# The eighth chunk's key turn and key copy left out of each head's linear attention

## The chip, the cores and the metric

The kernel runs on one core of a Trainium2 chip. The time is device microseconds of that core for one execution; the number before is the median of three runs.

## What is computed

A residual layer of two parts over 1024 tokens of width 512. The first part is linear attention with decay, over 32 heads of width 128. The reference scans it in blocks; each block reads the state left by the blocks ahead of it and then adds its own keys to it:

```python
def step(kv, blk):
    cq, ck, cv = blk
    scores = jnp.einsum('bhnd,bhmd->bhnm', cq, ck) * diag_decay
    intra = jnp.einsum('bhnm,bhmd->bhnd', scores, cv)
    inter = jnp.einsum('bhnd,bhde->bhne', cq * q_decay, kv)
    kv_next = kv * block_decay + jnp.einsum('bhnd,bhne->bhde', ck * k_decay, cv)
    return (kv_next, intra + inter)
kv0 = jnp.zeros((b, h, d, d), hidden_states.dtype)
_, out_blocks = jax.lax.scan(step, kv0, (qb, kb, vb))
...
xf = xf * jax.lax.rsqrt(jnp.mean(xf * xf, axis=-1, keepdims=True) + EPS)
normed = norm_w * xf.astype(attn.dtype)
gate = jax.nn.sigmoid(hidden_states @ gate_w.T)
return gate * normed @ out_w.T
```

The state that the last block leaves is thrown away. The second part is a mixture of 8 experts of which each token takes the two with the highest logits.

## The kernel before

**Heads and phases.** The 1024 tokens are eight tiles of 128. The kernel scans each head in eight chunks of 128 tokens (s = 0 to 7), where the reference has blocks of 32. Phase g does two things at once: it attends head g-1 (`attend`) and projects head g (`project`). So each of the eight steps of a phase holds a chunk of attention for one head and an eighth of the projection of the next. Phases 0 to 3 are written out, phases 4 to 31 are a loop over pairs, and what is left of phase 32 is the last head, in a piece of its own (`last_scores`, `last_state`). Even phases also compute the values of two heads (`ps_vo<-wl,xh`, 256 columns a matmul); odd phases from 3 on carry two finished heads through the output weights (`ps_vo<-wl,gh`, 512 columns).

**One chunk.** `scores(s)` on PE (TensorE) issues two things. A turn (L977) puts the chunk's keys `kT` with tokens on partitions into `ps_t`; then the product of keys and queries (L979) goes to `ps_s`. ACT (ScalarE) copies `ps_t` to `kn` times the key decay (L532); DVE (VectorE) multiplies `ps_s` by the mask into `pm` (L751). Between these and their use PE runs nine projection matmuls of 512 columns (L952 to L954; each fp32 product is made of three of them). Then, for s below `KVN` = 7, PE multiplies `kn` by the values into `ps_kv` (L1016) and DVE adds that to the state `kv` (L769, and L766 for chunk 0). All eight chunks then do `ps_o<-pm,v` (L1021) and, but for chunk 0, `ps_o<-qdT,kv` (L1026). Plain fp32 products are two passes, and so two records, on PE; the turn is one.

So the eighth chunk (s = 7) has no state product, but its keys are turned and copied all the same.

**Order and waits.** Each engine runs its own written order. Semaphores tie them together: `t_done` counts turns, `kn_ready` copies of `kn`, `s_done` and `pm_ready` score products and masked scores, and `kv_ready` states. They count through all heads, so a wait names a number such as eight (or, for states, seven) times the head plus the chunk. `kn`, `pm`, `ps_t` and `ps_s` are single buffers, but for chunks 1 and 3 of the last head, which use other places (`chunk_buffers`).

**Behind the heads** comes a tail: the rest of the output products, the two norms, the routing, a scatter of the rows to their experts (`slots_at`), the loads of the expert weights (`weh`, `wel`), and 23 expert tiles, each of which adds its rows to the output by a DMA from the POOL queue (`out<-relu,rows`, `out<-sq,rows`).

Of the kernel before, what the change touches and what calls it, by code (L numbers as in the profile page):

```python
# [18 lines left out]
HEADS, HD = 32, 128  # L19
# [58 lines left out]
def need(eng, semaphore, value):  # L78

    if not isinstance(value, int) or value > 0:  # L80
        eng.wait_ge(semaphore, value)


def layer(nc, x, weights, experts, head_consts, w_gate, b_gate, b_exp, route_consts, out):
    with ExitStack() as ctx:
# [405 lines left out]
        def _(act):  # L491
# [16 lines left out]
            def phase(g):  # L508
                attend, project, goes_out, before = g.flags()
                j = g.half  # L510
                prev = 1 - j

                def squares(head, k):

                    act.wait_ge(o_done, g.times(2, 2 * head + k + 1))
                    need(act, sq_added, g.times(2, 2 * head + k - 1))
                    nc.scalar.activation(sq[k][:, :], ps_o[k][:, :], ACT.Square).then_inc(sq_ready, 1)  # L517

                def gated_hi(head, k):

                    m = (j + head) % 2
                    act.wait_ge(gt_ready, g.times(2, 2 * head + k + 1))
                    nc.scalar.activation(gh[m][:, k * HALF:(k + 1) * HALF], gt[k][:, :], ACT.Copy,
                                         scale=cst[m][:, NW:NW + 1]).then_inc(gh_ready, 1)

                for s in range(TILES):
                    if attend:
                        if s == 0:
                            act.wait_ge(cst_in[prev], g.pair(16, 16 * j))
                        act.wait_ge(t_done, g.times(TILES, s + 1 - TILES))  # L530
                        pst, _, kn, _ = chunk_buffers(project, s)
                        nc.scalar.activation(kn[:, :], pst[:, 0:HD], ACT.Copy,  # L532
                                             scale=cst[prev][:, KD:KD + 1]).then_inc(kn_ready, 1)
                    if project and j == 0 and s >= 1:
                        act.wait_ge(v_done, g.pair(TILES, s))
                        nc.scalar.activation(v[:, s - 1, :], ps_vo[:, 0:2 * HD], ACT.Silu).then_inc(v_ready, 1)
                    if g.reg is None and g.base == 0 and s == 2:
                        for t in range(G1, TILES):
                            x_hi(t)
                    if before and s == 0:  # L540
                        squares(-2, 1)
                    if before and s == 1:
                        if j == 0:
                            need(act, y_done, g.pair(TILES, -TILES))
                        gated_hi(-2, 1)
                    if attend and s == 4:
                        squares(-1, 0)
                    if attend and s == 5:
                        if goes_out:
                            act.wait_ge(y_done, g.pair(TILES, 4 - TILES))  # L550
                        gated_hi(-1, 0)
                    if project:
                        for b, (what, th) in enumerate(ORDER):
                            if (HC * b + HC - 1) // PIECES != s:
                                continue
                            act.wait_ge(proj_done, g.times(BANKS, b + 1))
                            if what == "g" and before:
                                act.wait_ge(gt_ready, g.times(2, -2))
                            dst = {"q": qT, "k": kT, "g": gT}[what][j][:, th * HALF:(th + 1) * HALF]
                            src = ps_proj[b % 2][:, :]  # L560
                            if what == "g":
                                nc.scalar.activation(dst, src, ACT.Tanh, scale=0.5).then_inc(proj_ready, 1)
                            else:
                                nc.scalar.activation(dst, src, ACT.Silu).then_inc(proj_ready, 1)  # L564
                    if project and s == 5:
                        act.wait_ge(piece_in, g.times(16, 16))
                        nc.scalar.activation(piece_hi[:, :], piece[:, :], ACT.Copy).then_inc(piece_hi_ready, 1)
                    if g.reg is None and g.base == HEADS and s == 0:
                        act.wait_ge(raw_in[1], 16 * WLAST)
                        nc.scalar.activation(wh[1][:, :, V0:], raw[1][:, :, V0:], ACT.Copy).then_inc(w_hi[1], 1)  # L570
                    elif s % 2 == 0 and (g.reg is not None or g.base + 1 < HEADS):

                        if s == 0:
                            act.wait_ge(raw_in[prev], g.pair(16, 16 + 16 * j))
                            if j == 1:
                                act.wait_ge(v_done, g.pair(TILES, TILES))
                            elif before:
                                act.wait_ge(proj_done, g.times(BANKS))
                                need(act, y_done, g.pair(TILES, -TILES))
                        w_hi_chunk(prev, s // 2)  # L580
                if project and j == 0:
                    act.wait_ge(v_done, g.pair(TILES, TILES))
                    nc.scalar.activation(v[:, TILES - 1, :], ps_vo[:, 0:2 * HD], ACT.Silu).then_inc(v_ready, 1)
# [365 lines left out]
        def _(pe):  # L949
# [16 lines left out]
            def phase(g):  # L966
# [4 lines left out]
                def scores(s):  # L971

                    pst, pss = chunk_buffers(True, s)[0:2]
                    cols = slice(s * P, (s + 1) * P)
                    used = s - TILES
                    need(pe, kn_ready, g.times(TILES, used))
                    nc.tensor.transpose(pst[:, 0:HD], kT[prev][:, cols], ident[:, :]).then_inc(t_done, 1)  # L977
                    need(pe, pm_ready, g.times(TILES, used))
                    nc.tensor.matmul(pss[:, 0:P], kT[prev][:, cols], qT[prev][:, cols],  # L979
                                     start=True, stop=True).then_inc(s_done, 1)  # L980

                for s in range(TILES):
# [26 lines left out]
                    if attend:  # L1009
                        vs = v[:, s, prev * HD:(prev + 1) * HD]  # L1010
                        if s < KVN:
                            pe.wait_ge(kn_ready, g.times(TILES, s + 1 - TILES))
                            need(pe, kv_ready, g.times(KVN, s - KVN))
                            if s == 1 and j == 1:
                                pe.wait_ge(v_ready, g.pair(TILES, TILES))
                            nc.tensor.matmul(ps_kv[:, 0:HD], kn[:, :], vs, start=True, stop=True).then_inc(kv_done, 1)  # L1016
# [51 lines left out]
            def last_scores(s):  # L1068

                pst, pss = chunk_buffers(False, s)[0:2]  # L1070
                if s in (0, 4):
                    pe.wait_ge(proj_ready, BANKS * (HEADS - 1) + 2 + s // 2)
                if s == 1:
                    pe.wait_ge(proj_ready, BANKS * HEADS)
                cols = slice(s * P, (s + 1) * P)
                earlier = TAIL + (0, 0, 1, 2, 3, 5, 6, 7)[s]
                pe.wait_ge(kn_ready, earlier)
                nc.tensor.transpose(pst[:, 0:HD], kT[1][:, cols], ident[:, :]).then_inc(t_done, 1)
                pe.wait_ge(pm_ready, earlier)
                nc.tensor.matmul(pss[:, 0:P], kT[1][:, cols], qT[1][:, cols], start=True, stop=True).then_inc(s_done, 1)  # L1080

            def last_state(s):

                kn, pm = chunk_buffers(False, s)[2:4]
                vs = v[:, s, HD:2 * HD]
                pe.wait_ge(kn_ready, TAIL + s + 1)
                if s < KVN:
                    need(pe, kv_ready, KVN * (HEADS - 1) + s)
                    nc.tensor.matmul(ps_kv[:, 0:HD], kn[:, :], vs, start=True, stop=True).then_inc(kv_done, 1)
                o = ps_o[s // 4][:, (s % 4) * P:(s % 4 + 1) * P]  # L1090
# [12 lines left out]
            def base_tile(t):  # L1103

                if t == 0:
                    pe.wait_ge(y_added, PAIRED)
                if t == 1:
                    pe.wait_ge(kn_ready, TAIL + 4)
                if t == 2:
                    pe.wait_ge(pm_ready, TAIL + 4)  # L1110
                if t >= 3:
                    pe.wait_ge(x2_ready, t - 2)
                nc.tensor.matmul(ps_y[t % 3][:, :], ident[:, :], yacc[:, t, 0:HID], start=True, stop=False)
# [58 lines left out]
            def place(t):  # L1172

                m = t // G2
                if t == 0:
                    pe.wait_ge(bits_ready, 3)
                    pe.wait_ge(kn_ready, TILES * HEADS)
                if m >= 1:
                    pe.wait_ge(slot_ready, m)
                pe.wait_ge(sel_ready, m + 1)  # L1180
# [186 lines left out]
```

## Time and profile before

| | |
|---|---|
| median of 3 runs | 1312.49 us |
| the runs | 1314.14, 1310.2, 1312.49 us |
| the profiled execution | 1313.22 us |
| its span in the trace | 1311.4 us |
| PE busy | 1251.5 us, 95% |
| DVE, ACT, POOL busy | 509.3, 459.7, 292.5 us |

The profiled execution took 1.8 us more than its span; that is what lies around the span. The heads fill the span up to about 1152 us. The rest, some 160 us, is the tail. A matmul's start is recorded, its end is modelled, and matmuls overlap; so what one costs in a full stream is read from the distance between starts, not from its duration.

### The profile page before, as it was taken

The numbers are of one execution on the slowest core, as the hardware profiler recorded it, in microseconds if no ns is written. First come the engines' busy times: TensorE is split into PE (matmuls) and PEld (weight loads), VectorE is DVE, ScalarE is ACT, GpSimd is POOL, SyncE is SP. The second block draws the span as 40 slices with busy tenths as digits, with TensorE's granted clock in tenths as the row PEclk, the third lists the DMA queues.
The fourth block names the chain that finished last, engine by engine and source line by source line (L and its number), as shares of the span: only waits on it lengthen the run. The fifth ranks groups of instructions, "written<-read, shape, count | busy, mean of one in ns | idle before, by whom it ended". The sixth has DMA issues, their size and how long they took to land.

```text
span 1311.4 us, 22019 instructions
## 1 busy us (share of the span) xinstructions
PE 1251.5 (95%) x7356; PEld 1091.3 (83%) x7356; DVE 509.3 (39%) x1075; ACT 459.7 (35%) x954; POOL 292.5 (22%) x226
## 2 busy tenths in 40 slices
PE   5999999999999999999999999999999999983995
PEld 4888888989898888888888989888888888763774
DVE  6233334343434333333434343433333343474332
ACT  3343333333333333333333333333333333341322
POOL 3221122122122211211211212222121122124243
PEclk9999999999999999999999999999999999995898
DMA  8222221122222222222112222222222211499576
GB/s 283 85 85 85 85 71 60 61 79 84 84 84 84 84 68 84 84 84 80 60 58 70 84 84 84 84 84 76 76 84 84 84 60 63 147 388 310 114 138 108
DMA packets 53933, 132.98 MB, mean 101 GB/s; under 512 B 6608, under 2 KB 10832, under 8 KB 49424
## 3 DMA queue, kind: packets, MB, share of 16 engines
q1 hardware_dynamic: 49200, 122.09, 28.5%
q0 software_dynamic: 4704, 10.52, 4.4%
q8 instruction: 16, 0.26, 0.1%
q14 instruction: 13, 0.11, 0.0%
HBM read 84.44 MB, written 48.15 MB: 101 GB/s over the span
## 4 chain that ended last, share of the span: by engine, by line
PE 88%; DMA 4%; DVE 3%; issue 2%; ACT 1%; POOLq 1%; POOL 0%; SPq 0%; DVEq 0%; ACTq 0%
PE ps_proj L952 14%; PE ps_proj L954 14%; PE ps_proj L953 14%; PE ps_vo L952 9%; PE ps_vo L954 9%; PE ps_vo L953 9%; PE ps_s L979 4%; PE ps_o L1021 4%; PE ps_o L1026 4%; PE ps_kv L1016 4%; PE ps_t L977 2%; DMA out<-relu,rows 2%; DMA out<-sq,rows 2%; POOLq L467 1%; DMA raw<-weights 1%
## 5 line engine op out<-in xcount | busy, mean ns | idle before, releaser
L952 PE MATMUL ps_proj<-xl,wh 128*128 128x512 f32 x768 | 324.2, 422 | 1.9 <-DVE xl L709 1.9
L954 PE MATMUL ps_proj<-xh,wl 128*128 128x512 f32 x768 | 302.7, 394 | 0.0
L953 PE MATMUL ps_proj<-xh,wh 128*128 128x512 f32 x768 | 300.3, 391 | 0.0
L532 ACT ACTIVATE kn<-ps_t,cst 128x128 f32<-128x128 f32 x254 | 93.6, 368 | 501.3 <-PE ps_t L977 494.6
L751 DVE TENSOR_TENSOR pm<-ps_s,cst 128x128 f32<-128x128 f32 x254 | 74.0, 291 | 355.2 <-PE ps_s L979 354.7
L431 POOL TENSOR_TENSOR qdT<-qT,cst 128x512 f32<-128x512 f32 x64 | 97.7, 1527 | 396.0 <-ACT qT L564 208.5
L954 PEld LDWEIGHTS ps_proj<-xh,wl 128*128 128x128 f32 x768 | 144.5, 188 | 33.9
L952 PEld LDWEIGHTS ps_proj<-xl,wh 128*128 128x128 f32 x768 | 145.6, 190 | 24.0 <-DVE xl L709 2.8
L953 PEld LDWEIGHTS ps_proj<-xh,wh 128*128 128x128 f32 x768 | 145.8, 190 | 22.7
L419 POOL TENSOR_TENSOR sqacc<-sqacc,sq 128x512 f32<-128x512 f32 x64 | 82.8, 1294 | 366.0 <-ACT sq L517 366.0
L952 PE MATMUL ps_vo<-wl,xh 128*128 128x256 f32 x512 | 154.7, 302 | 0.0
L769 DVE SCALAR_TENSOR_TENSOR kv<-kv,cst,ps_kv 128x128 f32<-128x128 f32 x192 | 66.6, 347 | 222.2 <-PE ps_kv L1016 220.5
L954 PE MATMUL ps_vo<-wh,xl 128*128 128x256 f32 x512 | 145.1, 283 | 0.0
L953 PE MATMUL ps_vo<-wh,xh 128*128 128x256 f32 x512 | 144.7, 283 | 0.0
L714 DVE TENSOR_TENSOR wl<-raw,wh 128x640 fp32r<-128x640 f32 x128 | 122.6, 958 | 13.2 <-ACT wh L506 13.2
L952 PE MATMUL ps_vo<-wl,gh 128*128 128x512 f32 x246 | 107.9, 439 | 0.0
L953 PEld LDWEIGHTS ps_vo<-wh,xh 128*128 128x128 f32 x512 | 98.0, 191 | 0.4
L952 PEld LDWEIGHTS ps_vo<-wl,xh 128*128 128x128 f32 x512 | 97.8, 191 | 0.4
L954 PE MATMUL ps_vo<-wh,gl 128*128 128x512 f32 x246 | 97.7, 397 | 0.0
L954 PEld LDWEIGHTS ps_vo<-wh,xl 128*128 128x128 f32 x512 | 97.6, 191 | 0.0
L506 ACT ACTIVATE wh<-raw 128x640 fp32r<-128x640 f32 x132 | 97.0, 736 | 0.0
L953 PE MATMUL ps_vo<-wh,gh 128*128 128x512 f32 x246 | 96.2, 391 | 0.0
(175 smaller groups left out, 1909.0 us busy)
## 6 DMA issues: line engine op xcount, KB each, us to landing
raw<-weights SPq DMA_DIRECT2D x34, 1280.0 KB, 6.9
slots_at<-blank SPq DMA_DIRECT2D x64, 258.0 KB, 7.2
piece<-experts SPq DMA_DIRECT2D x32, 256.0 KB, 2.8
pieces_hi<-piece_hi SPq DMA_DIRECT2D x32, 256.0 KB, 2.0
pieces_lo<-piece_lo SPq DMA_DIRECT2D x32, 256.0 KB, 2.0
weh<-pieces_hi SPq DMA_DIRECT2D x8, 1024.0 KB, 13.2
wel<-pieces_lo SPq DMA_DIRECT2D x8, 1024.0 KB, 14.5
rows<-slots_at SPq DMA_DIRECT2D x23, 258.0 KB, 3.8
```

The costliest lines, as they stand in the source:

```text
L419: nc.gpsimd.tensor_tensor(sqacc[:, cols], sqacc[:, cols], sq[k][:, :], ALU.add).then_inc(sq_added, 1)
L431: nc.gpsimd.tensor_tensor(qdT[j][:, cols].rearrange("p (c i) -> p c i", i=P), qT[j][:, cols].rearrange("p (c i) -> p c i", i=P), cst[j][:, ...
L506: nc.scalar.activation(wh[j][:, c, 0:cols], raw[j][:, c, 0:cols], ACT.Copy).then_inc(w_hi[j], 1)
L532: nc.scalar.activation(kn[:, :], pst[:, 0:HD], ACT.Copy, scale=cst[prev][:, KD:KD + 1]).then_inc(kn_ready, 1)
L714: nc.vector.tensor_tensor(wl[j][:, c, 0:cols], raw[j][:, c, 0:cols], wh[j][:, c, 0:cols].bitcast(F32), ALU.subtract).then_inc(w_lo[j], 1)
L751: nc.vector.tensor_tensor(pm[:, :], pss[:, 0:P], cst[prev][:, MASK:MASK + P], ALU.mult).then_inc(pm_ready, 1)
L769: nc.vector.scalar_tensor_tensor(kv[(s + 1) % 2][:, :], kv[s % 2][:, :], cst[prev][:, BD:BD + 1], ps_kv[:, 0:HD], ALU.mult, ALU.add).then_ ...
L952: nc.tensor.matmul(ps, stat[0], mov[1], start=first, stop=False)
L953: nc.tensor.matmul(ps, stat[0], mov[0], start=False, stop=False)
L954: return nc.tensor.matmul(ps, stat[1], mov[0], start=False, stop=last)
L979: nc.tensor.matmul(pss[:, 0:P], kT[prev][:, cols], qT[prev][:, cols], start=True, stop=True).then_inc(s_done, 1)
L1016: nc.tensor.matmul(ps_kv[:, 0:HD], kn[:, :], vs, start=True, stop=True).then_inc(kv_done, 1)
```

## The change

For s = 7 the turn on PE and the copy on ACT are not issued, in the phases and in the last head. `t_done` and `kn_ready` then count seven a head, and every wait on them has its number changed to match. The waits on `pm_ready` keep their counts. In the last head the wait on `kn_ready` ahead of chunk 7's products goes as well.

```diff
                         if s == 0:
                             act.wait_ge(cst_in[prev], g.pair(16, 16 * j))
-                        act.wait_ge(t_done, g.times(TILES, s + 1 - TILES))
-                        pst, _, kn, _ = chunk_buffers(project, s)
-                        nc.scalar.activation(kn[:, :], pst[:, 0:HD], ACT.Copy,
-                                             scale=cst[prev][:, KD:KD + 1]).then_inc(kn_ready, 1)
+                        if s < KVN:
+                            act.wait_ge(t_done, g.times(KVN, s + 1 - KVN))
+                            pst, _, kn, _ = chunk_buffers(project, s)
+                            nc.scalar.activation(kn[:, :], pst[:, 0:HD], ACT.Copy,
+                                                 scale=cst[prev][:, KD:KD + 1]).then_inc(kn_ready, 1)
...
-                    used = s - TILES
-                    need(pe, kn_ready, g.times(TILES, used))
-                    nc.tensor.transpose(pst[:, 0:HD], kT[prev][:, cols], ident[:, :]).then_inc(t_done, 1)
-                    need(pe, pm_ready, g.times(TILES, used))
+                    if s < KVN:
+                        need(pe, kn_ready, g.times(KVN, s - KVN))
+                        nc.tensor.transpose(pst[:, 0:HD], kT[prev][:, cols], ident[:, :]).then_inc(t_done, 1)
+                    need(pe, pm_ready, g.times(TILES, s - TILES))
...
                         if s < KVN:
-                            pe.wait_ge(kn_ready, g.times(TILES, s + 1 - TILES))
+                            pe.wait_ge(kn_ready, g.times(KVN, s + 1 - KVN))
...
-                earlier = TAIL + (0, 0, 1, 2, 3, 5, 6, 7)[s]
-                pe.wait_ge(kn_ready, earlier)
-                nc.tensor.transpose(pst[:, 0:HD], kT[1][:, cols], ident[:, :]).then_inc(t_done, 1)
-                pe.wait_ge(pm_ready, earlier)
+                earlier = (0, 0, 1, 2, 3, 5, 6, 7)[s]
+                if s < KVN:
+                    pe.wait_ge(kn_ready, KVN * (HEADS - 1) + earlier)
+                    nc.tensor.transpose(pst[:, 0:HD], kT[1][:, cols], ident[:, :]).then_inc(t_done, 1)
+                pe.wait_ge(pm_ready, TAIL + earlier)
...
-                pe.wait_ge(kn_ready, TAIL + s + 1)
                 if s < KVN:
+                    pe.wait_ge(kn_ready, KVN * (HEADS - 1) + s + 1)
                     need(pe, kv_ready, KVN * (HEADS - 1) + s)
```

Two more waits behind this (`TAIL + 4` in `base_tile`, `TILES * HEADS` in `place`) are renumbered in the same way.

On PE, chunk 7 of the loop's second phase stands so before, with the semaphores that each row waits for:

```order
L953 MATMUL ps_vo<-wh,gh 128x512
L954 MATMUL ps_vo<-wh,gl 128x512
L977 MATMUL ps_t<-ident,kT 128x128 [waits kn_ready]
L979 MATMUL ps_s<-qT,kT 128x128 [waits pm_ready]
L952 MATMUL ps_proj<-xl,wh 128x512
```

and so in the changed kernel, whose lines are numbered one higher here:

```order
L954 MATMUL ps_vo<-wh,gh 128x512
L955 MATMUL ps_vo<-wh,gl 128x512
L980 MATMUL ps_s<-qT,kT 128x128 [waits pm_ready]
L953 MATMUL ps_proj<-xl,wh 128x512
L954 MATMUL ps_proj<-xh,wh 128x512
```

The turn and its wait are gone, and the score product stands right behind the output products. On ACT the last copies to `gT`, at the end of that phase, stand so before:

```order
L506 ACTIVATE wh<-raw 128x640
L530 REGISTER_ALU
L532 ACTIVATE kn<-ps_t,cst 128x128 [waits t_done]
L556 REGISTER_ALU
L562 ACTIVATE gT<-ps_proj 128x512 [waits gt_ready,proj_done]
```

and in the changed kernel:

```order
L557 REGISTER_ALU
L563 ACTIVATE gT<-ps_proj 128x512 [waits gt_ready,proj_done]
L506 ACTIVATE wh<-raw 128x640
L557 REGISTER_ALU
L563 ACTIVATE gT<-ps_proj 128x512 [waits gt_ready,proj_done]
```

The copy and the register instruction that made its wait's number are gone; what follows is the same.

## Rows read from the trace of the kernel before

**Rows 1.** The page: span, then busy time, share and instructions of PE.

```profile
span 1311.4 us, 22019 instructions
...
PE 1251.5 (95%) x7356; PEld 1091.3 (83%) x7356; DVE 509.3 (39%) x1075; ACT 459.7 (35%) x954; POOL 292.5 (22%) x226
```

**Rows 2.** Windows of 50 us: busy us of each engine, granted clock, DMA share, GB/s.

```profile
core 0: us, PE busy (x) PEld busy (x) DVE busy (x) ACT busy (x) POOL busy (x), PEclk, DMA share, GB/s
...
600.00:650.00 50.00, 50.00 (x283) 43.06 (x282) 19.24 (x40) 18.12 (x38) 8.25 (x6) 1.00 0.18 59
...
1150.00:1200.00 50.00, 37.84 (x234) 31.97 (x232) 36.37 (x127) 17.64 (x31) 19.47 (x19) 0.78 1.05 365
```

**Rows 3.** Timeline, PE and PEld, chunk 7 of an even phase: start, duration, engine, line.

```profile
603.84 0.28 PE L953 MATMUL ps_vo<-wh,xh 128*128 128x256 f32 x1
...
603.96 0.29 PE L954 MATMUL ps_vo<-wh,xl 128*128 128x256 f32 x1
603.98 0.14 PEld L977 LDWEIGHTS ps_t<-ident,kT 128*128 128x128 f32 x1
604.09 0.27 PE L977 MATMUL ps_t<-ident,kT 128*128 128x128 f32 x1
604.09 0.30 PEld L979 LDWEIGHTS ps_s<-qT,kT 128*128 128x128 f32 x2
604.19 0.39 PE L979 MATMUL ps_s<-qT,kT 128*128 128x128 f32 x2
...
604.33 0.47 PE L952 MATMUL ps_proj<-xl,wh 128*128 128x512 f32 x1
...
604.65 0.39 PE L953 MATMUL ps_proj<-xh,wh 128*128 128x512 f32 x1
...
604.88 0.40 PE L954 MATMUL ps_proj<-xh,wl 128*128 128x512 f32 x1
```

**Rows 4.** Timeline, PE, chunk 7 of phase 31, an odd one.

```profile
1135.63 0.27 PE L977 MATMUL ps_t<-ident,kT 128*128 128x128 f32 x1
1135.73 0.39 PE L979 MATMUL ps_s<-qT,kT 128*128 128x128 f32 x2
```

**Rows 5.** PE's groups by line and shape: the turns, with their count, busy us, mean ns.

```profile
L977 PE MATMUL ps_t<-ident,kT 128*128 128x128 f32 x248 | 67.2, 271 | 0.0
...
L1078 PE MATMUL ps_t<-ident,kT 128*128 128x128 f32 x6 | 1.6, 272 | 0.0
...
L1078 PE MATMUL ps_proj<-ident,kT 128*128 128x128 f32 x2 | 0.5, 272 | 0.0
```

**Rows 6.** The page's group of the copies to kn on ACT, with the idle time ahead.

```profile
L532 ACT ACTIVATE kn<-ps_t,cst 128x128 f32<-128x128 f32 x254 | 93.6, 368 | 501.3 <-PE ps_t L977 494.6
```

**Rows 7.** Timeline, ACT, the same chunk 7 as Rows 3.

```profile
604.39 0.37 ACT L532 ACTIVATE kn<-ps_t,cst 128x128 f32<-128x128 f32 x1 [1.68 <-PE ps_t L977]
604.66 0.38 ACT L536 ACTIVATE v<-ps_vo 128x256 f32<-128x256 f32 x1
...
606.70 0.60 ACT L562 ACTIVATE gT<-ps_proj 128x512 f32<-128x512 f32 x1 [1.66 <-PE ps_proj L954]
```

**Rows 8.** Timeline, PE and ACT, chunk 7 of the last head.

```profile
1151.59 0.27 PE L1078 MATMUL ps_t<-ident,kT 128*128 128x128 f32 x1
...
1151.90 0.37 ACT L532 ACTIVATE kn<-ps_t,cst 128x128 f32<-128x128 f32 x1 [1.49 <-PE ps_t L1078]
1151.92 1.02 PE L1113 MATMUL ps_proj<-yacc,ident 128*128 128x512 f32 x2
...
1152.78 0.38 PE L1094 MATMUL ps_o<-pm,v 128*128 128x128 f32 x2
```

**Rows 9.** The DMA queue's waits: the one ahead of the weh loads.

```profile
SPq L347 <- PE ps_proj L954: 2.0, 1, 2.0
```

**Rows 10.** Timeline, PE, in the tail: two neighbours at 1.2 GHz, two at 2.4 GHz.

```profile
1218.86 0.63 PE L952 MATMUL ps_vo<-wel,gxh 128*128 x1
1219.29 0.63 PE L953 MATMUL ps_vo<-weh,gxh 128*128 x1
...
1222.40 0.40 PE L953 MATMUL ps_proj<-weh,gxh 128*128 x1
1222.63 0.39 PE L954 MATMUL ps_proj<-weh,gxl 128*128 x1
```

More of the change, by code:

```diff
@@ L1107, in base_tile @@
                 if t == 1:
-                    pe.wait_ge(kn_ready, TAIL + 4)
+                    pe.wait_ge(kn_ready, KVN * (HEADS - 1) + 4)
                 if t == 2:
@@ L1176, in place @@
                     pe.wait_ge(bits_ready, 3)
-                    pe.wait_ge(kn_ready, TILES * HEADS)
+                    pe.wait_ge(kn_ready, KVN * HEADS)
                 if m >= 1:
```

## The prediction

> **What bounds the kernel now.** I read the page first [rows 1]: PE is busy for 1251.5 of 1311.4 us, and no other engine reaches 40%. A mean over stages does not say where a saving counts, so the windows come next [rows 2]. In the middle of the heads PE is busy for all 50 of 50 us at a granted clock of 1.00 (2.4 GHz), while ACT works 18.12 us and the DMA engines 18% of the time. There the stream of matmuls alone sets the pace. In the tail (the second window) PE falls to 37.84 of 50 us, the mean clock to 0.78 and the DMA share is full; that stage is bound by chains through several engines. What matters for this change is the head stage: the edit sits in chunk 7 of each head, and its PE part is on the path wherever PE has no idle time.
>
> Busy time is the wrong price there. The turns' group says 271 ns each and no idle time ahead of any [rows 5], but neighbouring records overlap. What a turn takes out of a full stream is the distance from its start to the start of what follows.
>
> **Part 1, the turn on PE.** In chunk 7 of an even phase the turn starts at 604.09 and the first pass of the score product at 604.19 [rows 3]; in an odd phase it is 1135.63 and 1135.73 [rows 4]. The rows are rounded to 0.01 us, so a slot is 0.10 us, or a little more. The chain around it narrows that: from L954 at 603.96 to L952 at 604.33 are 0.37 us, which hold the slot of the last 256-column product (0.12 us, from 603.84 to 603.96), then the turn and the two passes of L979. The two passes are recorded as 0.39 us with a single one of 0.27 to 0.28, so they start 0.11 us apart. I take 0.108 us for a turn, between 0.10 and 0.11.
>
> What sets that slot? Three 128-column passes in a row start some 0.11 us apart, while the 512-column ones start 0.23 us apart (604.65 to 604.88, [rows 3]); by their columns alone the small ones would take a quarter of that, 0.058 us. The weight loads tell why: the load of L977 begins at 603.98, the next at 604.09 [rows 3], again 0.11 us apart. So the loads pace the small passes. With the turn gone its weight load goes too, and the load for L979 can begin where L977's did, at 603.98, under the running L954. The score product then starts at about 604.09 instead of 604.19, and all behind it moves up by one slot. Nothing that L979 needs is late: it waits on `pm_ready` of chunk 6, made a whole step earlier.
>
> There are 248 + 6 + 2 = 256 turns [rows 5], eight a head, and 32 go. Of these 31 lie in phases 1 to 31, where PE has no idle time: 31 x 0.108 = 3.35 us. The last is that of the last head [rows 8]. There PE goes from the turn at 1151.59 through L1080 to L1113 and to L1094 at 1152.78, with no wait in it, so it adds 0.11 us. Sum 3.46 us; with 0.10 and 0.11 us a slot, 3.2 and 3.5 us. In even phases the step from L954 to the turn is 0.13 us (603.96 to 604.09) against 0.12 between the 256-column products; if that 0.01 goes as well, it is 0.15 us more over the 15 even phases that attend a head. I keep it as an end, 3.7 us with the slot at 0.11, since the row rounds.
>
> A rule of the Trainium skill bears on the size. "TensorE: Matmul & The Clock Gate", section "Back-to-back issue gap", gives an isolated gap of columns / 2.4 + 2.5 ns, 56 ns for 128 columns, and about 81 ns for each matmul in a stream of load and matmul pairs. The same page's section on LDWEIGHTS gives columns / 1.2, 107 ns for 128. By the first the 32 turns would be an estimated 1.8 us, by the second 2.6 us, by the third 3.4 us; the distances in rows 3 and 4 side with the third.
>
> **Part 2, the copy on ACT.** 32 copies of 368 ns [rows 6] are 11.8 us of ACT work. All of it lies beside PE. ACT waits 494.6 us in all for turns [rows 6], and in the chunk looked at it works 0.37 us on the copy, then copies the values, and again waits 1.66 us for PE's projection before `gT` [rows 7]. PE waits for neither of them in the heads: its groups have no idle time there. The values' copy moves up by 0.3 us or so, into slack. So the gain from ACT is 0. It would only be more if PE stood still for ACT, which no row of the heads shows. In the last head PE's chunk 7 products waited on `kn_ready` too; the copy ended at 1152.27 and PE came to L1094 at 1152.78 [rows 8], so this wait held nothing. Its partner, the masked scores, is made within the same 0.86 us of L1113, and both move up together.
>
> **Part 3, the renumbered waits.** For chunk 0 of the next head the turn now waits for the copy of chunk 6, one step older, and so earlier. The buffer `kn` is overwritten only after a turn that stands behind the state product of chunk 6 on PE. One instruction fewer reads each buffer, none more. In the loop some register instructions change places around the state product; they are PE's sequencer's work, which ran beside the same kinds of instruction before without a gap between matmuls. Price 0; if one of them showed in each of the 31 phases as 0.03 us, the size of the rounding that the rows allow, it would take 0.9 us off the gain. That is the low end: 2.5 us.
>
> **Part 4, does the tail pass it on?** The loads of the expert weights are released by PE: the queue's last wait ahead of `weh` is for the last projection product [rows 9]. What the tail waits for thus starts earlier with PE, and no date in it is fixed from the start of the kernel. The whole tail should move up by the 3.46 us. What can differ is the clock, granted 0.78 in the window from 1150 us [rows 2]. At 1.2 GHz a 512-column product takes a slot of 0.43 us, at 2.4 GHz 0.23 us [rows 10], so each one more or less on the lower level is 0.20 us if PE is on the path there. Ten of them are 2 us, about the spread of the three runs shown, 1310.2 to 1314.14 us. This is spread and not a shift.
>
> **The sum.** Against the profiled execution, 1313.22 - 3.46 = 1309.8 us (span 1311.4 - 3.46 = 1307.9 us). It ran 0.7 us above the median of 1312.49 us, so for a median the forecast is 1312.49 - 3.46 = 1309.0 us, 0.26% less.
>
> **The rivals.**
> *The weight load was hidden (chance 0.08).* If the stream can close up to what the columns take, the turn costs 0.058 us and the gain is 32 x 0.058 = 1.9 us: 1310.6 us. For it speaks that loads overlap matmuls everywhere; against it the 0.11 us distances in a row [rows 3].
> *The turn costs more than its slot (chance 0.05).* If it drains the array, or the ACT copies delayed something that PE stood behind, the price goes towards the recorded 271 ns: 32 x 0.271 = 8.7 us, 1303.8 us. Against it stands that the slot behind the turn is as short as any [rows 3, 4].
> *The tail takes it back and more (chance 0.05), slower than before.* The mechanism is the clock in the tail. PE comes to the norm and routing stage 3.5 us earlier in the chip's time, its idle stretches fall otherwise, and the clock is granted at 1.2 GHz for longer. Each 512-column product more there costs 0.20 us [rows 10]; from 18 on the gain is gone, and from 37 on (7.4 us) the kernel is slower than before by over 0.3%, say 1317 us. For it speaks the 0.78 of that window, against it that the tail's own sequence is unchanged and that its expert stage waits on DMA more than on PE.
> *The change does nothing on the path (chance 0.02).* The order of the changed kernel shows the turns gone, so only a wait that fills the slot could do this: 1312.5 us.
>
> **How the numbers follow.** The forecast has the other 0.80. A difference of 0.3% is 3.9 us, about what a measurement of this kernel can tell from no change, and the forecast lies just inside, at 3.46 us. With medians that scatter by about 1 us, a bit over a third of the forecast's 0.80 falls beyond 3.9 us: 0.29. With the 0.05 of the dear turn and a share of luck in the tail that is 0.35 for faster. Slower by over 0.3% is 0.05. The other 0.60 is within 0.3%. The range goes from 1306.4 us (3.7 us of gain and 2.4 us of scatter) to 1311.8 us (the low end of 2.5 us and 1.8 us of scatter), which takes in the hidden load too.
>
> **What would show it.** PE's groups: the turn at x217 in the phases and 7 in the last head, 32 fewer. In chunk 7 the score product should start 0.12 us behind the last 256-column product and 0.23 us behind the last 512-column one; a longer distance is the hidden-load rival. The phases up to the last head should end 3.35 us earlier, and the tail should be as long as before to within 2 us. ACT should have 11.8 us less of busy time and PE still no idle time in the heads. I would be wrong if idle time of PE appears between chunk 7 and the next head, or if the tail's windows show another clock and another length.

## The result, and the profile after

| | before | changed |
|---|---|---|
| median | 1311.95 us (12 runs) | 1308.73 us (12 runs) |
| ratio to before | | 0.9968, 95% interval 0.9961 to 0.9976 |
| profiled execution, its span | 1313.22, 1311.4 us | 1306.82, 1305.0 us |

One of the twelve executions of the changed kernel took 2531.96 us, for a reason that stays open; the median has it in, the ratio leaves it out, and the median of the other eleven is 1308.37 us.

The medians differ by 3.2 us, without that execution by 3.6 us; the ratio says 4.2 us, with 3.1 to 5.1 us as its interval. The forecast of 1309.0 us lies 0.3 us from the median, and its gain of 3.46 us inside the interval. By the ratio the change is faster by 0.32%, by the medians by 0.25%; the interval, 0.24 to 0.39%, holds values on both sides of 0.3%.

The page of the changed kernel, against [rows 1, 6]:

```profile
span 1305.0 us, 22020 instructions
...
PE 1245.7 (95%) x7324; PEld 1087.5 (83%) x7324; DVE 509.4 (39%) x1075; ACT 449.8 (34%) x922; POOL 292.3 (22%) x226
...
L533 ACT ACTIVATE kn<-ps_t,cst 128x128 f32<-128x128 f32 x222 | 81.8, 368 | 450.8 <-PE ps_t L978 445.2
```

PE and ACT each have 32 instructions fewer. ACT's busy time fell by 9.9 us and not by the 11.8 us that 32 x 368 ns make: a copy's record overlaps the next one by some 0.1 us ([rows 7]: the copy ends at 604.76, the next begins at 604.66), and busy time counts that once.

Chunk 7 of an even and of an odd phase in the changed kernel, PE and its weight loads, against [rows 3, 4]:

```profile
601.05 0.28 PE L954 MATMUL ps_vo<-wh,xh 128*128 128x256 f32 x1
...
601.17 0.28 PE L955 MATMUL ps_vo<-wh,xl 128*128 128x256 f32 x1
601.17 0.31 PEld L980 LDWEIGHTS ps_s<-qT,kT 128*128 128x128 f32 x2
601.29 0.39 PE L980 MATMUL ps_s<-qT,kT 128*128 128x128 f32 x2
...
636.24 0.39 PE L955 MATMUL ps_vo<-wh,gl 128*128 128x512 f32 x1
636.24 0.42 PEld L980 LDWEIGHTS ps_s<-qT,kT 128*128 128x128 f32 x2
636.47 0.38 PE L980 MATMUL ps_s<-qT,kT 128*128 128x128 f32 x2
```

The score product's load now begins with the product ahead of it, and its first pass follows that product by 0.12 and 0.23 us, one slot of a 256-column and of a 512-column product. The turn's slot has closed.

Where the 6.4 us between the two spans lie is read from the starts of two groups: the score products of the heads in the loop and the phases, and the turns of the expert rows in the tail. The view of one line gives them (count, shortest, median and longest ns, first and last start). Before, and changed:

```profile
L979 PE MATMUL ps_s<-qT,kT x496: 273/275/275, 52.5 to 1135.8; 128*128 128x128 f32 x166
...
L1203 PE MATMUL ps_o<-ident,rows x92: 270/272/447, 1213.3 to 1294.7; 128*128 128x128 f32 x92
```

```profile
L980 PE MATMUL ps_s<-qT,kT x496: 271/275/275, 51.2 to 1131.4; 128*128 128x128 f32 x166
...
L1205 PE MATMUL ps_o<-ident,rows x92: 270/272/447, 1209.0 to 1287.8; 128*128 128x128 f32 x92
```

| stretch | before | changed | difference |
|---|---|---|---|
| up to the first score product | 52.5 | 51.2 | 1.3 |
| first to last score product of 31 heads | 1083.3 | 1080.2 | 3.1 |
| on to the first expert rows | 77.5 | 77.6 | -0.1 |
| first to last turn of expert rows | 81.4 | 78.8 | 2.6 |
| the rest | 16.7 | 17.2 | -0.5 |

Only the second row is the change; the experiments show that it is the same in every execution. (The last head, which has one turn less too, is in the third row.) The others move by a microsecond or two from one execution to the next, as they do below between kernels whose code there is the same. The profiled execution of the changed kernel was its fastest, so its 6.4 us overstate the gain.

### The profile page after: what moved, and what is told of

Its sections match the earlier page's. It is cut to its first block, busy times and chain, and to the rows that moved or that the text cites. A ratio compares the mean times of both kernels' runs of the same rounds, so it can differ in the third digit from the quotient of the medians.

```text
span 1305.0 us, 22020 instructions
## 1 busy us (share of the span) xinstructions
PE 1245.7 (95%) x7324; PEld 1087.5 (83%) x7324; DVE 509.4 (39%) x1075; ACT 449.8 (34%) x922; POOL 292.3 (22%) x226
## 4 chain that ended last, share of the span: by engine, by line
PE 88%; DMA 4%; DVE 3%; issue 2%; ACT 1%; POOLq 1%; POOL 0%; SPq 0%; DVEq 0%; ACTq 0%
PE ps_proj L953 14%; PE ps_proj L955 14%; PE ps_proj L954 14%; PE ps_vo L955 9%; PE ps_vo L953 9%; PE ps_vo L954 9%; PE ps_o L1022 4%; PE ps_s L980 4%; PE ps_o L1027 4%; PE ps_kv L1017 4%; PE ps_t L978 2%; DMA out<-relu,rows 2%; DMA out<-sq,rows 1%; DMA xs<-x 1%; DVE stats L693 1%
## 5 line engine op out<-in xcount | busy, mean ns | idle before, releaser
L953 PE MATMUL ps_proj<-xl,wh 128*128 128x512 f32 x768 | 324.2, 422 | 1.9 <-DVE xl L710 1.9
L954 PE MATMUL ps_proj<-xh,wh 128*128 128x512 f32 x768 | 300.3, 391 | 0.0
L533 ACT ACTIVATE kn<-ps_t,cst 128x128 f32<-128x128 f32 x222 | 81.8, 368 | 450.8 <-PE ps_t L978 445.2
L953 PEld LDWEIGHTS ps_proj<-xl,wh 128*128 128x128 f32 x768 | 145.6, 190 | 24.0 <-DVE xl L710 2.8
L954 PEld LDWEIGHTS ps_proj<-xh,wh 128*128 128x128 f32 x768 | 145.8, 190 | 22.7
L953 PE MATMUL ps_vo<-wl,xh 128*128 128x256 f32 x512 | 154.3, 301 | 0.0
L954 PE MATMUL ps_vo<-wh,xh 128*128 128x256 f32 x512 | 144.4, 282 | 0.0
L953 PE MATMUL ps_vo<-wl,gh 128*128 128x512 f32 x246 | 107.6, 437 | 0.0
L954 PEld LDWEIGHTS ps_vo<-wh,xh 128*128 128x128 f32 x512 | 97.7, 191 | 0.3
L953 PEld LDWEIGHTS ps_vo<-wl,xh 128*128 128x128 f32 x512 | 97.5, 191 | 0.4
L1017 PEld LDWEIGHTS ps_kv<-v,kn 128*128 128x128 f32 x434 | 81.6, 188 | 17.2
## 6 DMA issues: line engine op xcount, KB each, us to landing
weh<-pieces_hi SPq DMA_DIRECT2D x8, 1024.0 KB, 13.9
```

The lines of the kernel that those rows point to most:

```text
L533: nc.scalar.activation(kn[:, :], pst[:, 0:HD], ACT.Copy, scale=cst[prev][:, KD:KD + 1]).then_inc(kn_ready, 1)
L953: nc.tensor.matmul(ps, stat[0], mov[1], start=first, stop=False)
L954: nc.tensor.matmul(ps, stat[0], mov[0], start=False, stop=False)
```

## The experiments

From the trace's starts I also took the time from one head's first score product to that of the head after next, within the loop. Before, it is 70.893 us for every pair, to 1 ns. In the changed kernel it goes up and down from pair to pair, between 70.67 and 70.72 us, in a pattern that repeats after four heads and is the same in other executions; its mean over such a pattern is 70.693 us. The table gives that mean wherever the pairs differ. That measures parts of a change to a few ns, where a median of runs has a microsecond of scatter.

| kernel | heads, first to last score product | two heads in the loop | total |
|---|---|---|---|
| before (one turn in chunk 7) | 1083.3 | 70.893 | |
| changed (none) | 1080.2 | 70.693 | 0.9968 (0.9961 to 0.9976) |
| turn, no copy | 1083.4 | 70.893 | 1.0005 (0.9994 to 1.0015) |
| copy, no turn | 1080.3 | 70.693 | 0.9981 (0.9969 to 0.9992) |
| counts of eight | 1080.3 | 70.693 | 1308.57 us, one run |
| two turns | 1086.5 | 71.093 | 1313.16 us, one run |
| four turns | 1094.1 | 71.587 | 1.008 (1.0061 to 1.0099) |
| four turns of 96 key columns | 1093.1 | 71.520 | 1323.18 us, one run |
| two products, 128 columns streamed | 1094.2 | 71.587 | 1324.67 us, one run |
| two products, 32 streamed | 1094.1 | 71.587 | 1323.49 us, one run |
| two products, 96 of weights, 32 streamed | 1091.7 | 71.433 | 1323.4 us, one run |
| four bf16 products | 1089.3 | 71.280 | 1316.17 us, one run |
| turn within the product | 1101.5 | 72.053 | 1.0192 (1.0175 to 1.0208) |
| the same, and in chunk 7 too | 1107.8 | 72.467 | 1339.03 us, one run |

Ratios are to runs of the kernel before on the same chip. A single run's total can't be compared from row to row: the chips differ, with the kernel before at 1313.61 us beside the counts of eight, 1310.19 us beside two turns, the bf16 products and the last row, 1311.16 us beside the 96 columns and the two products, and 1312.48 us beside the product with both sides cut. What follows rests on the two columns of the heads.

### PE's part and ACT's part

The turn put back alone (in the last head too, which is not shown):

```diff
                     if s < KVN:
                         ...
+                    else:
+                        need(pe, kn_ready, g.times(KVN))
+                        nc.tensor.transpose(pst[:, 0:HD], kT[prev][:, cols], ident[:, :])
```

> The changed kernel with the turn of chunk 7 put back on PE, in its old place, and nothing on ACT: nobody reads it. It tells PE's part of the change from ACT's. Theory (a turn costs PE its slot of about 0.108 us, ACT's copy nothing): all of the gain is gone, the time is that of the kernel before, 1312 us (ratio 1.000, 0.999 to 1.001), and two heads in the loop take 70.89 us between their first score products, as before, against 70.69 us in the changed kernel. Rival (the relief of ACT carries the gain): near the changed kernel, 1308.7 us (0.997).

Measured 1313.77 us beside 1313.61 us before, ratio 1.0005, and the loop to the ns as before. The whole gain is gone with ACT as relieved as in the changed kernel: its page says

```profile
PE 1251.2 (95%) x7356; PEld 1091.2 (83%) x7356; DVE 509.7 (39%) x1075; ACT 449.4 (34%) x922; POOL 292.3 (22%) x226
```

The mirror, the copy put back alone, with `kn_ready` counting eight a head and the waits on it at their old numbers:

```diff
                         if s < KVN:
                             act.wait_ge(t_done, g.times(KVN, s + 1 - KVN))
+                        else:
+                            act.wait_ge(s_done, g.times(TILES))
                         pst, _, kn, _ = chunk_buffers(project, s)
+                        if s == KVN:
+                            kn = kn_spare
```

> The changed kernel with the copy of chunk 7 put back on ACT, where it waits for chunk 7's score product, reads what lies in the turn's buffer and writes a spare tile nobody reads; kn_ready counts eight a head as before. No turn on PE. The mirror of the turn without a copy. Theory: ACT is hidden, so 1308.7 us (ratio 0.997, 0.996 to 0.998) with 32 copies more (11.8 us more of ACT's busy time) than the changed kernel. Rival (ACT carries it): 1312 us.

1310.71 us beside 1313.61 us, 0.9981 (0.9969 to 0.9992), with the loop at 70.693 us. The interval leaves out 1, and overlaps with the changed kernel's, 0.9961 to 0.9976; the loop is the same to the ns as in the changed kernel. So the copy is free in the heads, and the totals show no cost of it elsewhere. Its page:

```profile
PE 1244.2 (95%) x7324; PEld 1086.0 (83%) x7324; DVE 509.6 (39%) x1075; ACT 459.2 (35%) x954; POOL 292.2 (22%) x226
```

### The renumbered waits

```diff
-                            ...scale=cst[prev][:, KD:KD + 1]).then_inc(kn_ready, 1)
+                            ...scale=cst[prev][:, KD:KD + 1]).then_inc(kn_ready, 2 if s == KVN - 1 else 1)
```

with every wait on `kn_ready` back at its old number. The waits on `t_done`, all on ACT, keep their new ones.

> The changed kernel, but kn_ready is raised by two with the copy of chunk 6, so it counts eight a head and every wait on it keeps the number of the kernel before; turn and copy of chunk 7 stay out. It takes away the renumbering alone. The loop gained 0.200 us per two heads where 2 x 0.108 = 0.217 were expected. Theory A (the register instructions of the new numbers cost the missing 0.017 us): two heads take 70.68 us in the loop. Theory B (the missing part is how the stream settles, not the registers): 70.69 us, as in the changed kernel. Total 1306 to 1310 us in both.

70.693 us: theory B. The new numbers of `kn_ready`, and the register instructions that changed places for them, cost nothing. The missing part is in how the stream settles. Taken chunk by chunk from the starts of the score products' second passes, as means over the loop, the two steps that hold the removed turns are 111.0 and 108.4 ns shorter than before, and the other fourteen of the two heads together 19.4 ns longer, each by -10 to +18 ns. The sum is the 200 ns. What makes the other steps move by these few ns I did not find.

### What one more turn costs

```diff
+                    else:
+                        need(pe, kn_ready, g.times(KVN))
+                        for _ in range(4):
+                            nc.tensor.transpose(pst[:, 0:HD], kT[prev][:, cols], ident[:, :])
```

> The changed kernel with four turns of the same keys in chunk 7 in place of none (the kernel before has one); their results are not read. It gives the slope per turn in a place where PE never waits. Theory (paced by the weight load, 0.108 us each): 32 x 4 x 0.108 = 13.8 us above the changed kernel, 1322.5 us, and 0.43 us a head in the loop. Rival of the hidden load: 0.058 us each, 7.4 us, 1316 us. Rival of the recorded 0.271 us: 34.7 us, 1343 us.

1323.72 us, 10.1 us over before; the heads take 13.9 us more than in the changed kernel, 13.9 / (31 x 4) = 0.112 us a turn. The prices of 0.058 and 0.271 us are out. The same with two:

> The changed kernel with two turns in chunk 7 (before has one, the changed one none; four gave 71.587 us for two heads). It tells how a turn adds up over two heads: 70.693 with none, 70.893 with one, 71.587 with four. Theory (each turn has a slot of 0.108 to 0.111 us, and the rest of the stream settles by some 0.02 us up or down): 71.11 to 71.15 us. Rival (the first turn is cheap and each later one costs 0.116 us): 71.124 us, which would be inside that too; a step of under 0.20 or over 0.24 us from one to two would speak against both.

71.093 us: the second turn cost exactly what the first did, 0.100 us a head. That is below both forecasts, 71.11 to 71.15 and 71.124 us: both missed, and the step of 0.20 us lies on the bound that I had set for giving up both. Turns three and four cost 0.123 us each ((71.587 - 71.093) / 4). A local slot is 0.108 to 0.111 us in all of them; what settles around it takes or adds up to 0.02 us a head: one turn costs 0.100 us a head, two 0.200 and four 0.447, where that many slots of 0.109 are 0.109, 0.218 and 0.436 us.

### What sets the slot

The prediction said that the fp32 weight load paces the small passes. Two kernels cut one side of a pass, and one is a control for the second. The first loads 96 of 128 key columns; the edit is against the kernel with four turns:

```diff
-                            nc.tensor.transpose(pst[:, 0:HD], kT[prev][:, cols], ident[:, :])
+                            nc.tensor.transpose(pst[0:96, 0:HD], kT[prev][:, s * P:s * P + 96], ident[:, :])
```

> The changed kernel with four turns in chunk 7, each of only 96 of the 128 key columns as weights (the identity still streams 128 columns); results not read. Beside the four full turns it tells the weight load from the streaming. Theory (the load of the weights paces the small passes, its time goes with the columns of weights): a turn's slot is 96/128 of 0.108 us = 0.081 us, so 0.32 us a head above the changed kernel. Rival (the streamed columns, or a fixed cost per instruction, set the slot): 0.108 us as with full turns, 0.43 us a head.

Four turns of 96 columns take 12.9 / (31 x 4) = 0.104 us each; where they stand the four starts and the score product's are 0.44 us apart:

```profile
643.90 0.58 PEld L982 LDWEIGHTS ps_t<-ident,kT 128*96 128x96 f32 x4
644.13 0.60 PE L982 MATMUL ps_t<-ident,kT 128*96 128x128 f32 x4
...
644.57 0.39 PE L984 MATMUL ps_s<-qT,kT 128*128 128x128 f32 x2
```

(644.57 - 644.13) / 4 = 0.11 us. The theory, as it stood, failed here. Then plain products, two of two passes each, first as a control with 128 streamed columns and then with 32, as shown here:

```diff
+                    else:
+                        need(pe, kn_ready, g.times(KVN))
+                        nc.tensor.matmul(pst[:, 0:32], kT[prev][:, cols], ident[:, 0:32], start=True, stop=True)
+                        nc.tensor.matmul(pst[:, 0:32], kT[prev][:, cols], ident[:, 0:32], start=True, stop=True)
```

> The changed kernel with two plain fp32 products in chunk 7 (keys as weights, 128 columns of the identity streamed), two passes each, results not read. The control for the narrow one. Both theories: four passes more a head, 0.11 us each, 0.43 us a head above the changed kernel.

> As the control with 128 streamed columns, but only 32 are streamed; the weights stay 128 columns. Theory (the weight load paces): same as the control, 0.11 us a pass, 0.43 us a head. Rival (streamed columns pace): a quarter, or the floor of an instruction, 0.03 us a pass, 0.11 us a head.

Both 71.587 us. So neither the weights nor the streamed columns alone set the slot. A fixed cost for every pair of load and product would explain all of it, so I asked for the type, with four bf16 products (`every`, 128 x 128, all ones) in the same place:

> The changed kernel with four bf16 products of 128 x 128 (all ones as weights and as streamed columns) in chunk 7, into the turn's buffer, not read. The four turns with 128 and with 96 columns of weights cost the same, and so did 128 and 32 streamed columns, so neither the amount of weights nor of columns set the slot. Theory (a load of fp32 weights has a slot of its own of about 0.108 us): a bf16 pair of load and product is shorter, 0.058 us, so 0.23 us a head above the changed kernel. Rival (every pair of load and product takes 0.108 us in this stream, whatever the type): 0.43 us a head.

```profile
606.16 0.28 PE L955 MATMUL ps_vo<-wh,xl 128*128 128x256 f32 x1
606.28 0.23 PEld L984 LDWEIGHTS ps_t<-every 128*128 128x128 bf16 x4
606.29 0.40 PE L984 MATMUL ps_t<-every 128*128 128x128 bf16 x4
606.47 0.30 PEld L986 LDWEIGHTS ps_s<-qT,kT 128*128 128x128 f32 x2
...
606.52 0.44 PE L986 MATMUL ps_s<-qT,kT 128*128 128x128 f32 x2
```

Four bf16 pairs take 0.23 us (606.29 to 606.52), 0.058 us each, so a fixed cost per pair is out. Behind them the score product's first pass takes 0.06 us longer (its two are recorded as 0.44 and not 0.38 to 0.39 us), and the head as a whole 9.1 / 31 = 0.29 us where 0.23 was expected. The Trainium skill, "TensorE: Matmul & The Clock Gate", section "Back-to-back issue gap", has 56 ns for an isolated product of 128 columns at 2.4 GHz; by that rule the bf16 products agree, and the fp32 turns, at 108 ns, do not. The 81 ns that the prediction quotes from the same section for a stream of pairs fit neither kind here.

### A version that would gain, and didn't

If a pass costs what its fp32 load costs, columns behind the same weights are nearly free. Turn and score product both have the chunk's keys as weights. So one product streams the queries and the identity, 256 columns (`both`, whose making is not shown):

```diff
-                        nc.tensor.transpose(pst[:, 0:HD], kT[prev][:, cols], ident[:, :]).then_inc(t_done, 1)
...
-                    nc.tensor.matmul(pss[:, 0:P], kT[prev][:, cols], qT[prev][:, cols],
-                                     start=True, stop=True).then_inc(s_done, 1)
...
+                        nc.tensor.matmul(pss[:, 0:2 * P].rearrange("p (b i) -> p b i", i=P), kT[prev][:, cols], both,
+                                         start=True, stop=True).then_inc(s_done, 1)
```

> A version made of what the runs showed: if a pass of 128 streamed columns costs what its fp32 weight load costs, more columns behind the same weights are nearly free. In the heads the turn and the score product share their weights (the keys), so for chunks 0 to 6 one fp32 product streams 256 columns, the chunk's queries and the identity, in place of a turn and a product of 128; chunk 7 has the product alone. ACT copies from the score bank and DVE then waits for that copy, since both read one bank. The last head is left as it is. Theory: two passes of 0.119 us, the slot of the 256-column products, in place of three of 0.108: 0.087 us less for each of 217 chunks, 18.8 us less than the changed kernel, 1290 us (ratio 0.983). Rival (two passes of fp32 with 256 columns take the full time of their parts, or DVE's wait for ACT's copy reaches PE): no gain, 1305 us or more.

1335.9 us beside 1310.19 us, 1.9% slower by the ratio and not 1.7% faster. PE has no idle time in the heads (50.00 of 50 us in the window from 600 us), so DVE's new wait did not reach it. The product itself is dear:

```profile
607.78 0.28 PE L966 MATMUL ps_vo<-wh,xl 128*128 128x256 f32 x1
...
607.90 0.60 PE L992 MATMUL ps_s<-queries,kT 128*128 128x256 f32 x2
...
608.14 0.58 PE L964 MATMUL ps_proj<-xl,wh 128*128 128x512 f32 x1
...
608.56 0.39 PE L965 MATMUL ps_proj<-xh,wh 128*128 128x512 f32 x1
```

From 607.90 to 608.56 are 0.66 us; less the 0.23 us of L964 they leave 0.43 us for two passes of 256 columns, 0.215 us each (L964's own start is no help: its record is 0.58 us long and seems to begin before it streams). The 256-column products of the projection, written in the fp32r form, start 0.12 us apart (607.78 to 607.90). So plain fp32 columns stream at little over half the rate, 0.84 ns a column, and 128 of them take 0.107 us. The heads show the sum: 1101.5 - 1080.2 = 21.3 us for 217 chunks, 0.098 us each, against 2 x 0.215 - 3 x 0.108 = 0.106 us; the rest is of the size of what settles around a slot. My expectation had taken the price of a 256-column pass from the wrong kind of row. The heads are 18.2 us longer than before and the median 25.7 us; the other 7.5 us lie outside the heads. The profiled execution, the shortest of the five at 1332.02 us, has one stretch of 6.2 us of PE idle time ahead of the last head's first turn, put down to issue, which I did not follow up. With chunk 7's identity streamed too:

> The same version, but chunk 7's product streams the identity too, for nobody. It asks what the dead turn would cost where it needs no weight load of its own. Theory: 2 x 0.011 us a head, two heads 0.04 us longer than the version without it, 0.7 us in all. Rival (columns cost what they stream): 2 x 0.053 us a head, 0.21 us for two heads, 3.4 us in all.

6.3 us more in the heads, 6.3 / (31 x 2) = 0.10 us for each pass with 128 more columns: the rival's side, and twice its price, since it had been worked out at the full rate.

Now both cuts have one reading: two bounds, the load of 128 columns of fp32 weights and the half-rate streaming of 128 columns, that happen to be equal. The last kernel cuts both; the edit is against the one with 32 streamed columns:

```diff
-                        nc.tensor.matmul(pst[:, 0:32], kT[prev][:, cols], ident[:, 0:32], start=True, stop=True)
+                        nc.tensor.matmul(pst[0:96, 0:32], kT[prev][:, s * P:s * P + 96], ident[:, 0:32], start=True, stop=True)
```

> The control with two plain fp32 products in chunk 7, now with both sides cut: 96 columns of weights and 32 streamed columns, results not read. The merged version showed a 256-column fp32 pass at 0.214 us, so fp32 columns stream at half the rate of the projections' columns, and 128 of them take 0.107 us, as long as the load. Theory (two bounds that are equal at 128 x 128, the load and the half-rate streaming, so that cutting one alone shows nothing): with both cut the load of 96 columns is left, 0.081 us a pass in place of 0.11, and four passes are 0.12 us a head shorter than in the control, 0.31 us a head above the changed kernel. Rival (a floor per fp32 pass, whatever its size): as the control, 0.44 to 0.45 us a head above the changed kernel, 71.587 us for two heads.

```profile
643.39 0.25 PEld L982 LDWEIGHTS ps_t<-ident,kT 128*96 128x96 f32 x2
643.42 0.33 PE L982 MATMUL ps_t<-ident,kT 128*96 128x32 f32 x2
643.56 0.30 PEld L984 LDWEIGHTS ps_s<-qT,kT 128*128 128x128 f32 x2
643.59 0.47 PE L984 MATMUL ps_s<-qT,kT 128*128 128x128 f32 x2
```

The second product's two passes take 0.17 us (643.42 to 643.59), 0.085 us each; with 128 columns of weights and 32 streamed the same two stand 0.23 us apart:

```profile
643.39 0.39 PE L982 MATMUL ps_t<-ident,kT 128*128 128x32 f32 x2
...
643.62 0.47 PE L984 MATMUL ps_s<-qT,kT 128*128 128x128 f32 x2
```

The heads are (1094.1 - 1091.7) / 31 = 0.08 us shorter, less than the 0.12 us expected: of the four shortened loads the first lies under the product ahead of it, where it had cost nothing, and three at 0.027 us are 0.08 us. A floor per pass as long as the slot is out.

The load also accounts for the 0.06 us behind the bf16 products: there the load of the score product begins at 606.47, only 0.05 us ahead of the product's recorded start, and needs 0.11 us.

## Why the prediction was right, and where it was not

- **The bound.** PE's stream sets the pace of the heads, ACT does not. Shown both ways: the turn alone takes the whole gain away, the copy alone none of it.
- **The price of a turn.** 0.108 us was read from the rows ahead and behind, and the slot that closed is 0.108 to 0.111 us. The recorded 0.271 us would have forecast 8.7 us. One reading behind the figure did not come out, though: the 0.37 us from L954 to L952, less 0.12, leave 0.25 us for three passes, 0.083 us each. L952's record is 0.47 us long, its neighbours' 0.39 and 0.40, so its start is no measure. One row on, from 603.96 to L953 at 604.65, 0.69 us less 0.12 and 0.23 leave 0.34 us, 0.113 us each. The figure was held by the distances of 0.10 and 0.11 us between single starts, which were read rightly.
- **The sum over the heads: mis-sized.** The step "all behind it moves up by one slot" gave 31 x 0.108 = 3.35 us. It measured 3.1 us, 0.100 us a head, since the other chunks give back about 0.01 us a head. With 0.11 us for the last head, where the slot closed too (the score product starts 0.11 us behind the products ahead of it, and no turn lies between), that makes 3.2 us in place of 3.46 us. That the forecast of the time lies 0.3 us from the median is in part luck: it was counted from 1312.49 us, and the twelve runs before have 1311.95 us.
- **What sets the slot: half right.** That "the loads pace the small passes" was told as the cause. The load is one of two equal bounds. The step that failed is "by their columns alone the small ones would take a quarter of that, 0.058 us": it priced plain fp32 columns at the rate of the fp32r ones, where they take 0.107 us. So the rival's 1.9 us had no mechanism behind it either. For this change the difference had no price; for the version built on it, it was 46 us (1290 us expected, 1335.9 us measured, with the tail's part in it).
- **The waits and their registers.** Price 0, as forecast, shown for `kn_ready` by the kernel with the old counts. The low end that they had given the range was not needed.
- **The tail.** It passed the gain on, and its own length stayed within what other executions show: from the last score product to the first expert rows 77.5 us before, 77.6 changed, 78.4 with the copy alone, 78.8 with the old counts. In the profiled executions all of the span behind the last score product of the loop is 175.6 us before and 173.6 us changed, just at the "2 us" of the prediction; the experts alone differ by more, 81.4 against 78.8 us. The clock did not make that stage shorter: over it (1213.3 to 1294.7 us, and 1209.0 to 1287.8 us) it was granted at 0.93 in both. POOL waited less for its earlier additions to the output, 26.8 us in all against 30.1 us; whether that is the cause I did not test.
- **The clock behind the loop.** It did differ, in one execution and at another place than forecast:

```profile
1130.00:1156.00 26.00, 24.20 (x143) 19.80 (x142) 13.76 (x33) 10.51 (x21) 3.78 (x4) 1.00 0.70 255
```

```profile
1130.00:1156.00 26.00, 24.28 (x135) 20.27 (x134) 13.73 (x35) 9.03 (x18) 3.83 (x3) 0.93 0.83 299
```

The first line is the kernel before, the second the changed one, whose granted clock fell to 0.62 in the window from 1140 to 1144 us, within the last head. From the loop's last score product to that of chunk 7 the last head took 17.1 us, against 15.9 us before and 15.8 us with the counts of eight, where the clock was granted in full. So the fall is no fixed part of the change: it came with 1.2 us in one execution, by the mechanism of the third rival, and the medians show no gain taken back.

- **ACT's busy time.** 9.9 us less and not 11.8, for the overlap of records.
- **The chances.** The gain stood close to 0.3% in the forecast. By the ratio, 0.32%, the result fell just on the other side of it, where I had put 0.35 and not 0.60; by the medians, 0.25%, it did not, and the interval does not decide.

## What to carry to other kernels

In a stream without idle time, price an instruction by the distance between starts around it, and check that sum against a period of the loop: here its pattern repeats to a few ns, and tells parts of a change apart that medians can't. Work that nobody reads costs only where its engine is the bound; the dead copies on ACT were free, 31 dead turns on PE were 3.1 of 1312 us. Before building on the cause of a price, change one size at a time and then both: two equal bounds look like a fixed cost until both are cut.

## What the runs showed of the hardware

- Plain fp32 passes and fp32 turns stream a column in some 0.84 ns (0.215 us for 256; a turn with 96 columns of weights and 128 streamed still 0.11 us), products in the fp32r form in little over half of that (0.12 us for 256, 0.23 us for 512), at a granted clock of 1.00 for both.
- A load of fp32 weights holds a slot of 0.112 us for 128 columns (the passes with 32 streamed columns, 13.9 us in the heads for 31 x 4) and 0.085 us for 96. The Trainium skill, "TensorE: Matmul & The Clock Gate", section "LDWEIGHTS (loading the stationary operand)", gives columns / 1.2 ns, 107 and 80 ns; both slots lie 5 ns above that. A bf16 pair of 128 x 128 holds 0.058 us in all, so the load of 128 bf16 columns does not take the rule's 107 ns.
- A 128 x 128 fp32 pass stands where both bounds meet, so a pass with fewer weights or with fewer streamed columns is not shorter, and one with 256 streamed columns takes twice as long.
- Taking one 0.108 us pass out of a full stream changes other distances by up to 0.018 us a chunk in the mean over the loop, up or down, and the same in three kernels without the turn.
